# Cross attention: the products with the values in half groups at every even head, TensorE's other blocks at odd heads, the values' projection a round later

### What is the reference?

```python
q_in = query.transpose(0, 2, 1)              # query: x, 16 x 128 x 256
k_in = key.transpose(0, 2, 1)                # key, value: ctx_2048
v_in = value.transpose(0, 2, 1)
q = _split_heads(jnp.einsum('bsf,of->bso', q_in, Wq) + bq)     # 16 heads of 8
k = _split_heads(jnp.einsum('bsf,of->bso', k_in, Wk) + bk)
v = _split_heads(jnp.einsum('bsf,of->bso', v_in, Wv) + bv)
scores = jnp.einsum('bhqd,bhkd->bhqk', q, k) * scale
attn = jax.nn.softmax(scores, axis=-1)
out = jnp.einsum('bhqk,bhkd->bhqd', attn, v)
out = out.transpose(0, 2, 1, 3).reshape(b, -1, NUM_FEATURES)
out = jnp.einsum('bsf,of->bso', out, Wo) + bo
x = _layernorm(x + out.transpose(0, 2, 1), axis=-1)
```

### What was edited?

`attend` now takes two heads instead of four: eight half groups an item, at heads 4, 6, 8, 10, 12, 14 of the round and 0 and 2 of the next. TensorE's other blocks move to odd heads but for the output product, which goes to head 12: the transposes of the maxima from 2 to 3, of the output from 5 to 7 and from 8 to 9, the projections of queries and keys from 11 to 13. The values' projection and its copy move from heads 13 and 14 of round r to heads 1 and 2 of round r + 1. ScalarE's copies and two of VectorE's blocks move along; the second split of queries and keys goes from head 15 to head 1 of the next round. GpSimd fills the constant part of the four value tiles ahead of the rounds.

```diff
     HB = 4
+    HALVES = H // 2
     pr = [room.sb(f"pr{j}", [P, KC, D]) for j in range(2 * HB)]
...
             def work(r, j):
-                if isinstance(r, int) and r < R - 1:
-                    for n in (0, 1) if r == 0 else (r + 1,):
-                        nc.gpsimd.memset(V[n][:, :, :, FD + 1:VW], 0.0)
-                        nc.gpsimd.memset(V[n][:, :, :, FD:FD + 1], 1.0).then_inc(v_cleared, 1)
                 if exists(r):
...
             split(0)
             split(1)
+            for n in range(R):
+                nc.gpsimd.memset(V[n][:, :, :, FD + 1:VW], 0.0)
+                nc.gpsimd.memset(V[n][:, :, :, FD:FD + 1], 1.0).then_inc(v_cleared, 1)
             rounds(pool, work)
...
                 for h in range(H):
                     if exists(r - 2):
                         act.wait_ge(s_made, (r - 2) * H + h + 1)
-                        if h % HB == 0:
-                            reached(act, pv_done, (r - 2) * (H // HB) + h // HB - 1)
+                        if h % 2 == 0:
+                            reached(act, pv_done, (r - 2) * HALVES + h // 2 - 3)
                         nc.scalar.activation(pr[h % (2 * HB)][:], s_ps[h % 2][:], ACT.Exp).then_inc(p_ready, 1)
+                    if h == 1 and exists(r + 1) and (not isinstance(r, int) or r > 0):
+                        second_part(r + 1)
+                    if h == 2 and exists(r - 1):
+                        act.wait_ge(v_made, r)
+                        if isinstance(r, int) and r == 1:
+                            act.wait_ge(v_cleared, R)
+                        nc.scalar.copy(V[(j - 1) % R][:, :, :, 0:FD],
+                                       b_ps[:].rearrange("p c (o e) -> p c o e", o=2)[:, :, 0].rearrange(
+                                           "p c (h e) -> p c h e", h=H)).then_inc(v_ready, 1)
                     if h == 3 and exists(r - 3):
-                        act.wait_ge(pv_done, H // HB * (r - 2))
+                        act.wait_ge(pv_done, HALVES * (r - 2))
                         nc.scalar.copy(oT[:, 2:4], o_ps[1][:]).then_inc(oT_copied, 1)
-                    if h == 12 and exists(r + 2):
-                        take_qk(r + 2)
-                    if h == 15 and exists(r + 2):
-                        second_part(r + 2)
                     if h == 4 and exists(r - 1):
                         act.wait_ge(pair_turned, r)
                         reached(act, shifted, 32 * (r - 1))
                         nc.scalar.copy(shift[:], a_ps[0:NPAR * H, 1]).then_inc(shift_ready, 1)
-                    if h == 9 and exists(r - 3):
+                    if h == 10 and exists(r - 3):
                         act.wait_ge(onT_made, r - 2)
                         nc.scalar.activation(onT[:], a_ps[:, 0], ACT.Identity,
                                              bias=bias[:, 2:3]).then_inc(onT_copied, 1)
                     if h == 11 and exists(r - 2):
-                        act.wait_ge(pv_done, H // HB * (r - 2) + 2)
+                        act.wait_ge(pv_done, HALVES * (r - 2) + HALVES // 2)
                         nc.scalar.copy(oT[:, 0:2], o_ps[0][:]).then_inc(oT_copied, 1)
-                    if h == 14 and exists(r):
-                        act.wait_ge(v_made, r + 1)
-                        if isinstance(r, int) and r < R - 1:
-                            act.wait_ge(v_cleared, r + 2)
-                        nc.scalar.copy(V[j][:, :, :, 0:FD],
-                                       b_ps[:].rearrange("p c (o e) -> p c o e", o=2)[:, :, 0].rearrange(
-                                           "p c (h e) -> p c h e", h=H)).then_inc(v_ready, 1)
+                    if h == 14 and exists(r + 2):
+                        take_qk(r + 2)
...
-            def attend(b, i, g):
-
-                if g == 0:
+            def attend(b, i, k):
+
+                if k == 0:
                     pe.wait_ge(v_ready, b + 1)
-                if g % 2 == 0:
-                    reached(pe, oT_copied, 2 * (b - 1) + 1 + g // 2)
-                pe.wait_ge(p_ready, b * H + (g + 1) * HB)
+                if k % HB == 0:
+                    reached(pe, oT_copied, 2 * (b - 1) + 1 + k // HB)
+                pe.wait_ge(p_ready, b * H + 2 * k + 2)
                 for c in range(KC):
-                    for n in range(HB):
-                        h = g * HB + n
+                    for h in (2 * k, 2 * k + 1):
+                        n, g = h % HB, h // HB
                         m = nc.tensor.matmul(o_ps[g // 2][n * VW:(n + 1) * VW, g % 2], V[i][:, c, h],
                                              pr[h % (2 * HB)][:, c], start=(c == 0), stop=(c == KC - 1))
                 m.then_inc(pv_done, 1)
...
                         m.then_inc(m_made, 1)
-                    if h == 11 and exists(r + 2):
-                        reached(pe, onT_copied, r - 2)
-                        reached(pe, shift_ready, r)
-                        pe.wait_ge(qk_taken, r + 2)
-                        project_qk(r + 2)
-                    if h == 1 and exists(r - 3):
-                        attend(r - 3, (j - 3) % R, 3)
-                    if h == 5 and exists(r - 3):
+                    if h in (0, 2) and exists(r - 3):
+                        attend(r - 3, (j - 3) % R, HALVES - 2 + h // 2)
+                    if h == 1 and exists(r - 1):
+                        reached(pe, norm.row_ready, r - 3)
+                        pe.wait_ge(cin_ready, r)
+                        for c in range(KC):
+                            m = nc.tensor.matmul(b_ps[:, c, 0:P], cin[(j - 1) % 2][:, c * P:(c + 1) * P], w[:, 2],
+                                                 start=True, stop=True)
+                        m.then_inc(v_made, 1)
+                    if h == 3 and exists(r - 1):
+                        pe.wait_ge(pair_ready, r)
+                        reached(pe, o_ready, r - 3)
+                        if exists(r + 1):
+                            pe.wait_ge(qk_taken, r + 2)
+                        for c in range(KC):
+                            m = nc.tensor.transpose(a_ps[0:NPAR * H, 1, c * P:(c + 1) * P],
+                                                    pair[:, c].rearrange("p n h -> p (n h)"), ident[:])
+                        m.then_inc(pair_turned, 1)
+                    if h == 7 and exists(r - 3):
                         pe.wait_ge(oT_copied, 2 * (r - 2))
                         if exists(r + 1):
                             pe.wait_ge(qk_taken, r + 2)
@@ -785,33 +796,22 @@
                                 m = nc.tensor.transpose(to[:].rearrange("p c s -> p (c s)")[:, k * P:(k + 1) * P],
                                                         oT[:, k, c * P:(c + 1) * P], ident[:])
                         m.then_inc(nat_made, 1)
-                    if h == 2 and exists(r - 1):
-                        pe.wait_ge(pair_ready, r)
-                        reached(pe, o_ready, r - 3)
-                        if exists(r + 1):
-                            pe.wait_ge(qk_taken, r + 2)
-                        for c in range(KC):
-                            m = nc.tensor.transpose(a_ps[0:NPAR * H, 1, c * P:(c + 1) * P],
-                                                    pair[:, c].rearrange("p n h -> p (n h)"), ident[:])
-                        m.then_inc(pair_turned, 1)
-                    if h == 8 and exists(r - 3):
+                    if h == 9 and exists(r - 3):
                         pe.wait_ge(o_ready, r - 2)
                         for c in range(KC):
                             m = nc.tensor.transpose(a_ps[:, 0, c * P:(c + 1) * P],
                                                     o[:, c].rearrange("p h d -> p (h d)"), ident[:])
                         m.then_inc(onT_made, 1)
-                    if h == 10 and exists(r - 3):
+                    if h == 12 and exists(r - 3):
                         pe.wait_ge(onT_copied, r - 2)
                         nc.tensor.matmul(b_ps[:, 0], w[:, 3], onT[:], start=True, stop=True).then_inc(y_made, 1)
-                    if h == 13 and exists(r):
-                        reached(pe, norm.row_ready, r - 2)
-                        pe.wait_ge(cin_ready, r + 1)
-                        for c in range(KC):
-                            m = nc.tensor.matmul(b_ps[:, c, 0:P], cin[j % 2][:, c * P:(c + 1) * P], w[:, 2],
-                                                 start=True, stop=True)
-                        m.then_inc(v_made, 1)
-                    if h in (5, 9, 13) and exists(r - 2):
-                        attend(r - 2, i, (h - 5) // HB)
+                    if h == 13 and exists(r + 2):
+                        reached(pe, onT_copied, r - 2)
+                        reached(pe, shift_ready, r)
+                        pe.wait_ge(qk_taken, r + 2)
+                        project_qk(r + 2)
+                    if h >= 4 and h % 2 == 0 and exists(r - 2):
+                        attend(r - 2, i, (h - 4) // 2)
...
```

(4 more changed lines are left out.)

### What does the profiler show before the change?

The page is one execution under the profiler, slowest core; times in us unless marked ns, Lnnn a source line. Parts: engine busy times, 40 slices in busy tenths (PEclk is TensorE's granted clock), DMA queues, the critical chain, the costliest instruction groups (busy, mean ns, idle before and its releaser), DMA issues. The chain is left out here.

```text
span 1721.9 us, 30329 instructions
## 1 busy us (share of the span) xinstructions
PE 1453.4 (84%) x9462; PEld 1157.8 (67%) x9462; DVE 1110.8 (65%) x2791; ACT 984.1 (57%) x2393; POOL 720.6 (42%) x636
## 2 busy tenths in 40 slices
PE   6879999999999559999987899996965667999980
PEld 5767888888888425555546666665655656999980
DVE  4555656666665567777735633336469985888877
ACT  4766666666666417777765334332448775555551
POOL 3554666665556221111100046652215303666653
PEclk9999999999999759999996799998787856999995
DMA  3111000000000153223205158863100053999967
GB/s 131 53 49 50 1 1 2 1 1 1 1 1 1 34 155 77 69 73 81 62 2 165 46 158 227 231 150 98 50 1 1 1 205 96 279 279 280 280 210 244
DMA packets 83330, 165.61 MB, mean 96 GB/s; under 512 B 11969, under 2 KB 54737, under 8 KB 80881
## 3 DMA queue, kind: packets, MB, share of 16 engines
q1 hardware_dynamic: 67680, 131.87, 25.2%
q0 software_dynamic: 15072, 31.76, 7.0%
q10 hardware_dynamic: 432, 0.20, 0.0%
HBM read 129.75 MB, written 33.51 MB: 95 GB/s over the span
## 5 line engine op out<-in xcount | busy, mean ns | idle before, releaser
L302 POOL TENSOR_TENSOR all_ctx<-all_ctx,A_sin 128x512 f32<-128x512 f32 x128 | 165.4, 1292 | 233.2 <-ACT all_ctx L332 233.2
L841 DVE TENSOR_REDUCE B_negmax<-bank 128x2 f32<-128x512 f32 x256 | 165.2, 688 | 49.6 <-PE bank L763 46.8
L690 ACT ACTIVATE B_pr<-bank 128x512 f32<-128x512 f32 x256 | 147.8, 602 | 69.3 <-PE bank L754 67.1
L331 ACT COPY all_ctx<-bank 64x512 f32<-64x512 f32 x128 | 74.7, 583 | 180.5 <-DVE A_qT L495 177.4
L2353 PE MATMUL bank<-F_t,F_w 128*128 128x128 f32 x1264 | 155.9, 277 | 0.4 <-ACT F_t L2248 0.4
L2353 PEld LDWEIGHTS bank<-F_t,F_w 128*128 128x128 f32 x1264 | 149.2, 194 | 0.8 <-issue 0.8
L763 PE MATMUL bank<-B_KS,B_QS 128*128 128x256 bf16 x512 | 104.3, 289 | 17.8 <-DMA B_QS<-spread 14.3
L185 PE MATMUL bank<-A_xT_hi,A_wqk_hi 128*128 128x512 f32 x256 | 108.4, 424 | 11.1 <-DVE A_wqk_lo L464 11.1
L754 PE MATMUL bank<-B_QS,B_KS 128*128 128x256 bf16 x512 | 99.1, 277 | 11.4 <-DMA B_QS<-B_shift 6.7
L483 DVE RECIPROCAL A_inverse<-A_total 128x4 f32<-128x4 f32 x64 | 11.1, 174 | 150.7 <-ACT all_ctx L359 150.7
L2185 POOL DMA_INDIRECT all_ctx<-rows,F_index x79 | 76.9, 974 | 72.1 <-DVE F_index L2467 48.3
(11 more groups left out here) (427 smaller groups left out, 4262.8 us busy)
## 6 DMA issues: line engine op xcount, KB each, us to landing
F_w<-in_m_wb SPq DMA_DIRECT2D x79, 514.0 KB, 5.0
C_lines<-in_f_wb SPq DMA_DIRECT2D x18, 608.0 KB, 5.1
BC_up<-in_f_wb SPq DMA_DIRECT2D x14, 608.0 KB, 4.5
spread<-B_part SPq DMA_DIRECT2D x16, 384.0 KB, 2.8
c_acc<-C_zero SPq DMA_DIRECT2D x2, 2304.0 KB
BC_down<-in_f_wb SPq DMA_DIRECT2D x7, 608.0 KB, 5.2
all_ctx<-in_wqk SPq DMA_DIRECT2D x16, 256.0 KB, 3.1
F_w_all<-in_m_w SPq DMA_DIRECT2D x1, 4096.0 KB, 12.6
```

Source lines behind the costliest of these rows:

```text
L302: nc.gpsimd.tensor_tensor(to, to, sin[:, None, :].to_broadcast([P, BG, P]), ALU.mult).then_inc(turned[i], 1)
L690: nc.scalar.activation(pr[h % (2 * HB)][:], s_ps[h % 2][:], ACT.Exp).then_inc(p_ready, 1)
L841: nc.vector.tensor_reduce(negmax[:, :, g], m_ps[g % 2][:], AX.X, ALU.max, negate=True).then_inc(max_ready, 1)
```

### How long did it take before?

| what | us |
|---|---|
| median of 3 runs | 1725.47 (1723.6 to 1728.2) |
| the profiled execution's own time | 1723.69 |
| span of its profile | 1721.9 |
| TensorE busy, whole span | 1453.4 (84%) |
| VectorE busy | 1110.8 (65%) |
| ScalarE busy | 984.1 (57%) |
| GpSimd busy | 720.6 (42%) |
| the row maxima, VectorE (L841), 256 times | 165.2 busy, 688 ns each |
| the exponentials, ScalarE (L690), 256 times | 147.8 busy, 602 ns each, 69.3 idle ahead of them |
| TensorE clock granted, 650 to 860 us | 1.00 in each of seven stretches of 30 us |

### What was predicted before the run?

TensorE was taken to become the bound: 14.1 us of work a round, with half groups at 7.4 us for 4.0, becomes 17.4, plus 0.3 of waits: 17.7 against 16.50 us. Over 16 rounds about 20 us more: 1746 us, between 1731 and 1760.

### Did it help?

Change in run time: +2.0%.

The changed kernel takes 1760.44 us (median of 4 runs, 1760.05 to 1761.58) against 1726.66 us before: ratio 1.0202, 95% interval 1.0184 to 1.022, so 34 us slower. The profiled execution took 1760.36 us, its span is 1758.5 us.

What follows compares the result with a forecast made beforehand.

Steps and rivals of the forecast that it cites:

- The direction: Whole kernel: slower, by about 20 us, at a chance of 0.78; faster had 0.15, within 0.3% had 0.07.
- the main mechanism: TensorE's blocks with the values: a half group keeps two products in a row, so eight cost 7.4 us, four cost 4.0.
- the price of a half group: TensorE's block of two heads in `attend`: two products in a row per column, priced at 0.92 us.
- TensorE becomes the bound: TensorE's round: needs 17.4 us of work after the change and waits little, 0.3 us added.
- nearly all of TensorE's waits go: TensorE's round: spreading its blocks should remove nearly all of the 2.4 us of stalls.
- Sixteen rounds: Cross attention: the loss of 1.2 us a round counted in each of 16 rounds, about 20 us.
- Moving the values' projection a round later and filling the value tiles ahead of the rounds: Cross attention's rounds and the fills ahead of them: should cost nothing that ends last.

### Why was the prediction wrong?

The forecast was 20 us slower, at 1746 us; the kernel became 34 us slower, at 1760.44 us, just outside the range of 1731 to 1760 us. The direction and the main mechanism held; the size of the loss did not.

**The main cause: a half group costs TensorE what a whole group costs, and there are twice as many.** The products with the values have only 32 output columns a head. Four heads in four column groups run at the same time; a half group fills two of the four groups, and in each it still has two f32 products in a row, one for each half of the keys' positions. Measured: 1.01 us for a group of four heads, 0.99 us for one of two. With whole groups put back alone, and every other move kept, the round fell from 19.12 to 16.74 us and the time to 1728.97 us, 1.0021 of the kernel before. With half groups alone in the old order it was 1771.3 us, 1.0265. With the half group's four products spread over all four column groups, one in a row in each (which leaves out the sum over the two halves of the positions), a half group took 0.57 us and the kernel 1729.99 us. The Trainium skill, "TensorEngine Tiling (Array Packing)", section "Tiling Modes", says that an array cut into four tiles of 128 x 32 runs them independently; the trace agrees, since the eight products of a whole group, 0.43 us each, end in 1.01 us.

**The step that missed: the price of a half group.** It was put at 0.92 us, 0.06 us beyond two products in a row (0.86 us). But what a block takes beyond its products does not shrink with the number of heads: 0.15 us beside 0.86 in a whole group, 0.13 beside 0.86 in a half group, 0.14 beside 0.43 where one product is in a row. And the step into a block was left out, 0.31 us where scores follow each other in 0.22 us. A block therefore costs about 0.22 us for going in and out beside its products, 1.08 us in all. Eight blocks at 0.16 us more than was reckoned are 1.3 us a round, nearly all of the gap between the 17.7 us forecast and the 19.12 us measured. The kernel before had the same gaps at its four blocks, and its work is about 14.5 us a round, not 14.1.

**Right: TensorE becomes the bound.** By the starts of its blocks its work is about 18.8 us of the 19.12 us round: 16 pairs of scores at 0.44 to 0.45, eight half groups at 1.08, and about 3.0 for the rest. The 0.3 us of waits that were forecast are what is left.

**Nearly right in size, but not for the reason given: nearly all of TensorE's waits go.** Spreading TensorE's blocks over the heads was expected to take away nearly all of 2.4 us of waits a round. They fell from about 2.0 to 0.3 us. The largest one before, ahead of the transposes of the output, is gone; the first line is from the kernel before, the second from the one after:

```profile
762.81 1.06 PE L785 MATMUL bank<-all_ident,B_oT 128*128 128x128 f32 x8 [0.69 <-ACT B_shift L701]
...
763.50 1.04 PE L796 MATMUL bank<-all_ident,B_oT 128*128 128x128 f32 x8
```

But with whole groups at the new places about 2.2 us of waits a round remain: this wait is gone there too, and waits for exponentials and row maxima stand in its place. So spreading alone takes up nothing. Half groups at the old places bring the waits down to about 1.0 us (a round of 19.80 us with about 18.8 us of work), and the moves take up 0.68 us more (19.80 against 19.12 us). That fits TensorE having become the slowest engine, which the others wait for.

**Sixteen rounds were too many, which by luck hid part of the miss.** 16 x 2.62 would be 42 us. The loss of 2.6 us holds for eleven rounds (28.7 us together); the last four, in which the row maxima run out, lose only 3.7 us together. Between the stage's first score and its first output product 6.0 us are lost (57.25 us before, 63.21 after), of which 2.4 us do not show in the time of the first output product, since the stage's first score starts that much sooner in the profile after.

**Moving the values' projection a round later and filling the value tiles ahead of the rounds were expected to cost nothing that ends last.** In the changed kernel that held: from 669 to 900 us TensorE waits 1.6 us in all, each time for a row maximum. The second split of queries and keys, which moved too and of which the forecast said nothing, is what a shorter round comes up against, as far as the timelines show. In the run with the half group's products spread over four column groups TensorE had 15.4 us of work a round and the round took 17.0 us, with a wait of about 1.3 us at most of the rounds' starts for the row of maxima that a DMA brings into `QS`. That DMA stands in its queue behind the reload of the split parts:

```profile
765.81 0.40 SPq L609 DMA_DIRECT2D spread<-B_part  x1
...
768.58 0.71 SPq L620 DMA_DIRECT2D B_KS<-spread  x1
...
771.95 0.28 SPq L621 DMA_DIRECT2D B_QS<-spread  x1
772.28 1.20 SPq L628 DMA_DIRECT2D B_QS<-B_shift  x2
```

The split parts leave 4.0 us after the round's first score (761.85) and the next round's first score comes 13.0 us after that (778.86), 17.0 us together. In the kernel before they left 2.4 us after the round's first score, since the second split came at the last head of the round:

```profile
757.46 0.38 PE L754 MATMUL bank<-B_QS,B_KS 128*128 128x256 bf16 x2
...
759.85 0.40 SPq L608 DMA_DIRECT2D spread<-B_part  x1
```

That this move alone sets the 17.0 us is read from the timelines; no run took it back.

### What carries over to other kernels?

When an engine runs narrow products side by side, price a block by the products in a row in its busiest column group and add a fixed cost for each entry and exit; cutting the block across the columns keeps that price and doubles the count. Keep all column groups filled (here 0.57 against 0.99 us for the same four products, in a run that leaves out a sum which a usable kernel would have to make elsewhere; what that costs was not measured). Before blocks are spread to fill idle time, check whether the sum of the engine's work still fits into the old round, because idle time in front of another engine is no gain when the spread work itself grows.

### What did the runs show of the hardware that was not expected?

A small cast on VectorE takes 0.18 us in all 16 rounds before and 0.85 us (median) after. Before, in VectorE's and GpSimd's timelines:

```profile
756.41 1.15 POOL L649 TENSOR_TENSOR B_rest<-B_full,B_part 128x512 f32<-128x512 f32 x1 [12.76 <-ACT B_part L678]
...
758.26 0.18 DVE L854 CAST B_high<-B_negmax 128x32 bf16<-128x32 f32 x1
```

and after:

```profile
755.23 1.16 POOL L650 TENSOR_TENSOR B_rest<-B_full,B_part 128x512 f32<-128x512 f32 x1 [15.34 <-ACT B_part L678]
755.57 0.85 DVE L854 CAST B_high<-B_negmax 128x32 bf16<-128x32 f32 x1
```

The moved copies let GpSimd's subtraction start 0.34 us ahead of the cast, and the cast ends 0.03 us after the subtraction does (756.42 against 756.39). So it does in each of the 14 rounds after that have a subtraction, within 0.05 us; in the last two, which have none, the cast takes 0.18 us. Before, the subtraction was over 0.70 us ahead of the cast's start (757.56 against 758.26). With half groups alone in the old order the cast takes 0.18 us in every round. The Trainium skill, "SBUF — State Buffer", section "SBUF: two separate sides", says that the port pair shared by VectorE and GpSimd is locked for a whole instruction and that a VectorE instruction that needs it waits; the ends of the two instructions here agree. The long cast delays the row maxima behind it: with whole groups at the new places it takes 0.83 us in a round in which TensorE then waits 0.61 us for a row maximum. That the cast causes this wait is read from the order of the timelines; no run gave the subtraction its old place there.
